# A two-layer cross-interaction network in float32 on one core: the diagonal chunk of layer 1 is issued as 64-row by 64-column matmuls next to the halves of one chunk of layer 2

**Profile.** The page is one execution under the profiler, slowest core; times in us unless marked ns, Lnnn a source line. Parts: engine busy times, 40 slices in busy tenths (PEclk is TensorE's granted clock), DMA queues, the critical chain, the costliest instruction groups (busy, mean ns, idle before and its releaser), DMA issues.

```text
span 1380.7 us, 18839 instructions
## 1 busy us (share of the span) xinstructions
PE 1356.1 (98%) x6276; PEld 484.2 (35%) x6276; DVE 1184.3 (86%) x396; ACT 548.8 (40%) x1430; POOL 1187.1 (86%) x420
## 2 busy tenths in 40 slices
PE   6899999999999999999999999999999999999998
PEld 1233333333333333333333333333333333333332
DVE  6788888888888888888888888888888888889875
ACT  3343434434434434344434344343444343443422
POOL 6889888889889898889898888988898988889883
PEclk9999999999999999999999999999999999999999
DMA  9766665666655666655756656666556666566530
GB/s 334 208 184 172 167 194 156 179 182 173 176 178 163 178 175 169 193 165 163 189 168 175 184 166 180 172 168 191 167 162 190 162 172 186 163 182 179 141 69 1
DMA packets 56597, 237.28 MB, mean 172 GB/s; under 512 B 8198, under 2 KB 9222, under 8 KB 52486
## 3 DMA queue, kind: packets, MB, share of 16 engines
q1 hardware_dynamic: 51170, 228.68, 58.3%
q10 hardware_dynamic: 5412, 8.40, 2.3%
HBM read 228.66 MB, written 8.39 MB: 172 GB/s over the span
## 4 chain that ended last, share of the span: by engine, by line
PE 96%; DMA 2%; SPq 1%; ACT 0%; DVE 0%; issue 0%; ACTq 0%
PE acc L511 96%; DMA xs<-xp 1%; DMA hrep<-h_scratch 1%; SPq L210 0%; DMA h_scratch<-h 0%; DVE z L402 0%; ACT h L326 0%; SPq L232 0%; SPq L231 0%; SPq L227 0%; SPq L226 0%; PE acc L592 0%; DVE pooled L450 0%; ACT h L373 0%; ACT h L310 0%
## 5 line engine op out<-in xcount | busy, mean ns | idle before, releaser
L402 DVE TENSOR_TENSOR z<-hrep,operand 128x3072 f32<-128x3072 f32 (+1 forms) x256 | 786.8, 3087 | 128.1 <-PE acc L511 77.0
L511 PE MATMUL acc<-z,w2s 128*64 128x512 f32 x4096 | 889.5, 595 | 7.0 <-DVE z L402 4.5
L461 POOL TENSOR_TENSOR z<-hrep,xs 128x1024 f32<-128x1024 f32 (+1 forms) x256 | 741.9, 2924 | 101.0 <-PE acc L511 94.3
L291 ACT COPY operand<-xs 128x1024 f32<-128x1024 f32 x384 | 387.5, 1015 | 632.4 <-DVE z L402 331.2
L511 PEld LDWEIGHTS acc<-z,w2s 128*64 128x64 f32 x4096 | 316.1, 137 | 575.1 <-issue 547.4
L511 PE MATMUL acc<-z,w1s 128*64 128x512 f32 x2048 | 448.9, 596 | 13.5 <-DVE z L420 8.8
L402 DVE TENSOR_TENSOR z<-xs,operand 128x3072 f32<-128x3072 f32 x124 | 382.6, 3088 | 45.5 <-ACT operand L291 32.1
L461 POOL TENSOR_TENSOR z<-xs 128x1024 f32<-128x1024 f32 x124 | 360.3, 2925 | 66.6 <-PE acc L511 63.1
L511 PEld LDWEIGHTS acc<-z,w1s 128*64 128x64 f32 x2048 | 158.0, 138 | 298.1 <-issue 287.9
L326 ACT ACTIVATE h<-acc,bias_s 128x64 f32<-128x64 f32 x248 | 73.6, 321 | 12.8 <-PE acc L511 12.8
L297 ACT ACTIVATE h<-h 128x64 f32<-128x64 f32 x256 | 61.7, 242 | 39.8 <-issue 39.8
(11 more groups left out here) (10 smaller groups left out, 5.9 us busy)
## 6 DMA issues: line engine op xcount, KB each, us to landing
xs<-xp SPq DMA_DIRECT2D x256, 512.0 KB, 3.3
hrep<-h_scratch SPq DMA_DIRECT2D x32, 2048.0 KB, 13.7
diag<-x SPq DMA_DIRECT2D x64, 256.0 KB, 3.8
diag<-x SPq DMA_DIRECT2D x64, 128.0 KB, 3.7
h_scratch<-h ACTq DMA_DIRECT2D x64, 128.0 KB, 2.6
w2s<-w SPq DMA_DIRECT2D x1, 768.0 KB, 13.8
w1s<-w SPq DMA_DIRECT2D x3, 128.0 KB, 6.3
hrep<-w1t SPq DMA_DIRECT2D x3, 128.0 KB, 6.4
```

Of the source, the lines that this page charges most:

```text
L291: act.copy(operand[at(s, i)[1]][:, :], xs[:, x_parity, slot, :]).then_inc(operand_ready, 1)
L402: dve.tensor_tensor(z[:, place, 0:many, :], vectors(s, i, parity, 0, many), operand[buffer][:, :].unsqueeze(1).broadcast_to((P, many, W)), ...
L461: pool.tensor_tensor(z[:, place, lo:BLK, :], vectors(s, i, parity, lo, BLK), xs[:, x_parity, slot, :].unsqueeze(1).broadcast_to((P, BLK - ...
L511: mm = pe.matmul(acc[h * FEAT:(h + 1) * FEAT, :], weights[0:count], values[:, h * T:(h + 1) * T], start=first, stop=last)
```

**Old kernel.**

| what | value |
|---|---|
| median of 3 runs | 1381.8 us |
| profiled execution, its own time | 1382.47 us |
| span in its profile | 1380.7 us |
| TensorE busy | 1356.1 us (98%), 6276 matmul records |
| weight loads (overlap the matmuls) | 484.2 us (35%) |
| VectorE busy | 1184.3 us (86%) |
| GpSimd busy | 1187.1 us (86%) |
| ScalarE busy | 548.8 us (40%) |
| granted TensorE clock, mean | 0.995 |

**Reference program.**

```python
x0 = x[:, :, None, :]                 # x is (512, 64, 64): batch, feature, embedding
h = x
for W, b in ((W1, b1), (W2, b2)):     # W is (64, 64*64)
    z = (x0 * h[:, None, :, :]).reshape(512, 64 * 64, 64)
    h = relu(einsum('oc,bcd->bod', W, z) + b[None, :, None])
    xs.append(h)
pooled = sum(concatenate(xs, axis=1), axis=2)
y = pooled @ Wfc.T + bfc
```

**Modification.** The diagonal of groups 1 to 31 no longer runs as a chunk of its own ahead of layer 2. It is split into rows 0 to 63 and rows 64 to 127 (`zd` grows to 128 partitions, the last 32 are zero), and so is chunk 0 of the first unit of layer 2. Each half is two matmuls of 64 rows by 64 columns of the array. The lower half of the diagonal (into `acc1`) is issued next to the upper half of chunk 0 (into `acc2`), and, after chunks 2 and 3, the lower half of chunk 0 next to the upper half of the diagonal. Chunk 1 goes first. `zd_used` is signalled at the end of the unit. Group 0's diagonal stays as it was.

```diff
-        zd = sb("zd", [DIAG, W])
+        zd = sb("zd", [P, W])
...
+            dve.memset(zd[DIAG:P, :], 0.0).then_inc(gap_ready, 1)
...
-                pool.tensor_tensor(zd[:, :], diag0[:, :], diag1[:, :], ALU.mult
+                pool.tensor_tensor(zd[0:DIAG, :], diag0[:, :], diag1[:, :], ALU.mult
                                    ).then_inc(zd_ready, 1)
...
-            def diagonal(g):
+            def diagonal0():
+
+                pe.wait_ge(zd_ready, 1)
+                chunk(acc2, w1s[0:DIAG, C1], zd[0:DIAG, :], False, True).then_inc(zd_used, 1)
+
+            def rows(acc, weights, values, lo, first, last):
+
+                for h in range(HALVES):
+                    mm = pe.matmul(acc[h * FEAT:(h + 1) * FEAT, :], weights[lo:lo + FEAT],
+                                   values[lo:lo + FEAT, h * T:(h + 1) * T],
+                                   start=first, stop=last)
+                return mm
+
+            def use_with_diagonal(s, g):
+
+                n, (place, _) = number(s, ONE), at(s, ONE)
                 pe.wait_ge(zd_ready, g + 1)
-                acc = acc2 if fixed(g) and g == 0 else acc1
-                chunk(acc, w1s[0:DIAG, C1], zd[:, :], False, True).then_inc(zd_used, 1)
+                pe.wait_ge(zv_ready, n + 1)
+                chunk(acc2, w2s[:, 1], z[:, place, 1, :], True, False)
+                rows(acc1, w1s[:, C1], zd, 0, False, False)
+                rows(acc2, w2s[:, 0], z[:, place, 0, :], FEAT, False, False
+                     ).then_inc(halves_used, 1)
+                chunk(acc2, w2s[:, 2], z[:, place, 2, :], False, False)
+                pe.wait_ge(zg_ready, n + 1)
+                pe.wait_ge(halves_used, s + 1)
+                chunk(acc2, w2s[:, 3], z[:, place, 3, :], False, False)
+                rows(acc2, w2s[:, 0], z[:, place, 0, :], 0, False, False).then_inc(z_used, 1)
+                rows(acc1, w1s[:, C1], zd, FEAT, False, True).then_inc(zd_used, 1)
...
-            diagonal(0)
+            pe.wait_ge(gap_ready, 1)
+            diagonal0()
...
-                        if not is_last(s):
-                            diagonal(s + 1)
...
-                    use(s, i)
+                    if i == ONE and not is_last(s):
+                        use_with_diagonal(s, s + 1)
+                    else:
+                        use(s, i)
```

More of the change, by code:

```diff
@@ L148, in build @@
         zd_used = sem("zd_used")
+        gap_ready = sem("gap_ready")
+        halves_used = sem("halves_used")
         h1_ready = sem("h1_ready")
```

**After the run.** The edit cost 1.5% of the run time.

| kernel | median | lowest to highest | ratio to the kernel before, 95% interval |
|---|---|---|---|
| before | 1381.45 us (4 runs) | 1380.95 to 1383.46 | |
| changed | 1401.64 us (4 runs) | 1400.58 to 1402.28 | 1.0148 [1.0136, 1.016] |

What follows compares the result with a forecast made beforehand. TensorE was taken to bound the kernel. Nothing saved on the 1382 us, plus four drains of 0.165 us in each of 31 steps (20 us), gave 1402 us; forecast 1400 us, range 1379 to 1437.

Steps and rivals of the forecast that it cites:

- What bounds the kernel: Full step: TensorE busy for all 42.00 us, VectorE and GpSimd 5 us to spare; its stream's changes show in 31 steps.
- At best nothing is saved: Diagonal and chunk 0: 1.72 us a step before; eight quarter matmuls, four side by side, again 1.72 us.
- The loss per change of height: Four full-height/half-height changes a step each wait 0.165 us for the array to drain: 20 us, 1402 us; slower 0.63.
- The rival of two quarters at a time: Diagonal and chunk 0: only two quarters run at once, 3.44 us instead of 1.72, 53 us more, 1435 us; slower 0.63 overall.
- The rival of faster quarters: Quarter matmuls stream faster than halves, hiding the diagonal beside chunk 0: 27 us less, 1355 us; faster 0.15.
- two of the rivals: TensorE's stream: shape changes cost nothing, 1382 us (same 0.22); or only two quarters run at once, 1435 us (slower 0.63 overall).
- The later relu of acc1: On ScalarE the relu comes one unit, 3.4 us, later; VectorE's spare 5 us should cover that.

**Why the prediction was right.**

The main cause of the 20.2 us (1381.45 to 1401.64 us) is that TensorE's stream breaks at each change between matmuls on 128 rows and matmuls on 64 rows of the array, four times a step, for about 0.155 us each: 4 x 0.155 x 31 steps = 19.2 us. The last 1.0 us is less than the spread of the runs (1.7 to 2.5 us).

**What bounds the kernel.** The forecast said that TensorE has no idle time in a full step, so that whatever its stream gains or loses is seen in the end. It held: the step of the trace grew from 42.06 to 42.68 us, and 31 times that is 19.2 of the 19.8 us between the spans. The part that the page's busy share cannot show (98% in both) shows in the starts of the matmuls.

**At best nothing is saved.** The forecast counted the diagonal and chunk 0 as two full-height chunks, 1.72 us, and eight quarter matmuls, four abreast, as the same 1.72 us. Both runs that bear on it agree. With two groups of four directly one behind the other, the passes inside start 0.43 us apart, the pace of full-height matmuls, after a first one of 0.48. With the diagonal left out of the changed kernel altogether the time is 1401.99 us, the same as with it: two quarters hold the array as long as four. So the diagonal does run at no cost beside half of chunk 0, but chunk 0 takes two slots for it in place of one. The page "TensorE: Matmul & The Clock Gate" of the Trainium skill (Part 3, Packing small matmuls) says that matmuls on different tiles of the array overlap, starting some 4 ns apart. The trace agrees on the overlap; in its nanoseconds the four start at 696.759, 696.766, 696.773 and 696.779 us, so 6 to 7 ns apart here.

**The loss per change of height.** The forecast took 0.165 us for each of four changes, from a record's length (592 ns) less its share of the stream (430 ns), and got 20 us. Measured are 0.155 us, in two parts: 0.10 to 0.11 us before the first matmul of the other height, and 0.05 us between its first and second pass. That the sum comes so near is partly luck, since two errors cancel. The wait before the first matmul is not the whole way through the array that the forecast took: the first matmul starts 0.07 us ahead of the modelled end of the one before it, so the term was 0.06 us too large. And the forecast had no term for the weights. The weight load, which normally runs one pass ahead of its matmul, starts at the change only with the first matmul, 0.81 us after the load before it, and the second pass then comes 0.05 us late. That 0.05 us goes with the late load and not with the height as such: a full-height chunk whose load VectorE had held up, at the start of the kernel before, shows the same 0.48 us in place of 0.43. That is one place in a trace and not an experiment, and what holds the stream for the 0.10 us, the array emptying or something else that comes with the change, no run separates.

That the changes are the cause, and not the matmuls between them, is shown by two runs: with as many quarter matmuls but two changes a step the kernel took 1392.45 us, and with a single group of two quarters (half of the diagonal alone, two changes) 1393.09 us, each with a step 0.30 to 0.31 us longer than before. With the same order, waits and signals but full-height matmuls alone it took 1382.2 us. So no change gave 1382.2 us, two gave 1392 to 1393 us, four gave 1402 us.

The page "TensorEngine Tiling (Array Packing)" of the Trainium skill (Tiling Modes, Key Properties) states the rule: "Changing tiling mode (not just tile) drains the TensorE". The trace agrees that the change breaks the stream, by 0.155 us each time, while the four tiles of one pass start within 0.02 us of one another. Its list (Tiling Modes, Available Configurations) has tiles of 128, 64 and 32 rows. In this trace the 96-row diagonal between 128-row chunks lost nothing, so it seems to run as one of the 128-row kind; that is inferred.

**The rival of two quarters at a time (1435 us).** It did not happen: all four started within 0.02 us of one another, and without the diagonal's two the kernel took 1401.99 us, not 53 us less.

**The rival of faster quarters (1355 us).** It did not happen either: a pass takes 0.43 us on quarters as on halves.

**The range and the chances.** The range, 1379 to 1437 us, takes in two of the rivals as well (1382 and 1435), so it is the sum at 1402 us that the result bears out. The forecast gave 0.63 to slower without saying from what size on; the 1.5% measured are clear of the noise and under 2%.

**The later relu of acc1.** The forecast had the relu 3.4 us later on ScalarE and let VectorE's spare 5 us of a step cover it. ScalarE's wait ahead of the relu doubled, from 122.7 us over 30 waits to 247.6 over 31, which is 3.9 us a step: the four chunks of the forecast, and the time lost at the changes on top. TensorE did not feel it: with full-height chunks in the changed order, the same waits and the signal just as late the kernel took 1382.2 us, ratio 1.0005 [0.9996, 1.0015]. There VectorE waited 47.9 us in all for the h1 that comes back, where it had waited 24.5, so less than 1 us more a step, well inside its spare time.

**What to carry to other kernels.**

Matmuls on disjoint quarters of the array do run side by side, but cutting a full chunk in two to fill the gap beside a part-full one gives back just what it takes. By the same count something should be gained where two chunks of at most 64 rows share a slot: one slot of 0.86 us against two changes of height at 0.155 us each. That is an estimate from the figures of these traces; no run tried it. Count slots first (two before, two after), then add a price for each change between full-height and half-height matmuls, and keep matmuls of one height together. When TensorE is the limit and its busy share reads the same before and after, compare the distance between the starts of its matmuls and of its weight loads, since their lengths cover gaps of a tenth of a microsecond. The prices here are of float32 matmuls of 512 columns at a granted clock of 1.00.

**What the runs showed of the hardware.**

The step from 96 rows to 64 made a chunk dearer, not cheaper. A 96-row chunk held the array for 0.86 us, and a 64-row chunk for 1.01 us (692.13 to 693.14 us, with half of the diagonal issued alone), and 0.10 us more was lost on the way in (691.17 to 692.13 us for a chunk of 0.86). It is the change of height that is paid, not the row count: with two groups of 64-row matmuls directly one behind the other, the passes after the first kept the full-height pace of 0.43 us. Entering 64-row matmuls and returning from them cost the same, about 0.155 us each way.

Of each change, 0.05 us is the second pass coming late behind weights that were not loaded ahead (0.48 us in place of 0.43). A full-height chunk that was held up by VectorE in the kernel before shows the same 0.48 us, with no change of height.
